# Three edits of a hybrid block on one Trainium2 core: the scan's chunk boundaries, the shared expert's chunks, and a quarter of the lane one-hots

## The chip, the cores and the metric

The kernel runs on one core of a Trainium2 chip. The metric is the device time of one execution in microseconds (us). Engines: TensorE (PE, its weight loads PEld), VectorE (DVE), ScalarE (ACT), GpSimd (POOL) and SyncE (SP), which work side by side and meet at semaphores.

## What is computed

The input is 8 sequences of 256 tokens of width 128, so 2048 rows. Four stages follow each other, each added to the rows:

```python
x = x + mamba(_layernorm(x))     # conv of 4 taps, dt, B, C, scan over 256 steps, gate silu(z), projection
x = x + moe(_layernorm(x))       # a shared expert for all rows + 2 of 8 experts a row
x = x + attention(_layernorm(x)) # 16 heads of width 8, causal
x = x + moe(_layernorm(x))       # the same weights again
```

The scan, for 256 channels and 16 states, and the experts:

```python
h = h * exp(A * dt_t) + xc_t * B_t * dt_t ;  y_t = sum(h * C_t)      # over the 16 states
y = (y + x_conv * D) * silu(z) ;  out = residual + y @ W_out
out = silu(xf @ Ws1 + bs1) @ Ws2 + bs2                               # the shared expert
for e in range(8): out += w_e[:, None] * (silu(xf @ We1[e] + be1[e]) @ We2[e] + be2[e])
```

## The kernel before

Everything stays in SBUF. Rows are cut into 4 chunks of 512. The order of work is written out by hand for each engine; an engine runs its own list in order, and semaphores tie the lists.

**The scan.** A chunk has 8 groups (`NP`), 32 in all (`NG2`); the loop variable `g` counts them, `c` is the chunk and `m` the group in it. A group holds two states for both halves of the channels, so four scans `u` of 128x512.

- VectorE runs, for each group, `scan(g, 0)` to `scan(g, 2)`, an input product (`inputs`, L1613), `scan(g, 3)` (L1625) and the second input product. Each scan of the next group writes the buffer of the same `u`, so it waits for the state sum that read it.
- ScalarE makes decays (L1449), the spread rows of C (L1456) and scaled copies for turned inputs (L1474).
- GpSimd multiplies each scanned state by C (L1323).
- TensorE spreads rows of B and C over the partitions (L1795, L1803), turns inputs (L1823) and sums the states into banks 4 and 5 with an identity (`sum_state`, L1832). In its list a group is: spread B for the group after, sum 0, spread C, sum 1, turn, sum 2, turn, spread C, sum 3.

At a chunk's end, `gate_y` (L1632, VectorE) takes the sums out of banks 4 and 5 into `ybuf`, GpSimd multiplies them by the gate (L1329), `project_y` (TensorE, L1839, 16 products into bank 7) projects them and `residual` (VectorE, L1644) adds them to the rows. The first sum of a new chunk overwrites its bank, so it waits for `gate_y`. For a chunk `c - 1` VectorE calls `gate_y` after all of group `m == 0` of chunk `c`, and `residual` after group `m == 1`. GpSimd's two gate products come after the same group's state products, and `project_y` stands in TensorE's list inside that group too:

```python
                if c and m == 0:
                    gate_y(c - 1)
                if c and m == 1:
                    residual(c - 1)
```

GpSimd also makes the step sizes (`step_size`, L1297, two sums a chunk, before groups 1 and 2 of the chunk before) and the step inputs (`step_input`, L1302, before groups 3 and 4).

**An FFN** (run twice, `k` is 0 or 1). Rows are normalised, turned and routed. The shared expert's first layer of chunk `c` is four products of 512 columns (`shared1`, L693), its Silu is ScalarE's `shared` (L410), its second layer 32 products of 128 columns (`shared2`, L702), its sum onto the rows VectorE's `add_shared` (L571). Routing gives each of the 4096 row copies a block and a lane in sorted order. VectorE writes 32 one-hots of the lanes, 128x128 in bf16 (L565), announced in four parts by `lo`; ScalarE and GpSimd scale the block one-hots (L430, L470); TensorE multiplies the two in 64 small products (`slots`, L736), VectorE reads the table of rows from bank 6 (L582), and GpSimd starts the gathers with it (L457). VectorE then works out which expert each item has (L586 to L600) and copies the first weights (L608).

The expert loop has 39 items (`NB`) of 128 rows. TensorE, for item `n`: turn the gathered rows of `n + 2` (L753), first layer of `n + 1` (L763), second layer of `n` (L772). ScalarE takes the turned rows out (L415) and applies Silu (L422); VectorE copies weights (L608) and adds results (L615, L619); GpSimd gathers and scatters (L457, L463). After the loop the results come back by DMA (L493) and are combined with the rows (L667).

The shared chunks stand in TensorE's list thus: 0 and 1 beside the routing, `shared1(2)` ahead of `slots`, `shared2(2)` behind them, one product of `shared1(3)` in each of items 12 to 15 (`LAST = 3 * WR`), and `shared2(3)` behind the loop:

```python
            shared1(2)
            for r in range(4):
                slots(r)
            shared2(2)
```

## Time and profile before

| | us |
|---|---|
| median of 3 timed runs (lowest, highest) | 753.0 (752.35, 753.09) |
| the profiled execution | 745.3 |
| its span | 743.5 |
| busy: TensorE, VectorE, ScalarE, GpSimd | 647.6, 540.6, 483.7, 399.7 |
| mean granted clock of TensorE | 0.942 of 2.4 GHz |

In the span's time the set-up ends at about 64 us, the scan runs to 271, the first FFN to 410, attention to 608, and the second FFN to the end. In the rows below a line L is a line of the kernel before; a row's first number is its start in us of the span. "Idle before" is how long the engine stood before the row, and the arrow names what ended that.

### The profile page before, as it was taken

How to read it: one execution, taken by the hardware profiler on the slowest of the kernel's cores; microseconds unless marked ns; L12 is line 12 of the kernel's file. 1: busy time of each engine (PE TensorE's matmuls, PEld its weight loads, DVE VectorE, ACT ScalarE, POOL GpSimd, SP SyncE). 2: the span in 40 equal slices, each digit the busy share in tenths (PEclk: the TensorE clock that was granted, in tenths of full speed). 3: DMA queues.
4: the chain of work that ended last, by engine and by line, in shares of the span. 5: the costliest groups of instructions: out<-in, count | busy, mean ns of one | idle time of the engine just before them, and what ended most of it. 6: DMA issues, size and time to landing. Idle time of an engine off the chain costs nothing.

```text
span 743.5 us, 14374 instructions
## 1 busy us (share of the span) xinstructions
PE 647.6 (87%) x4493; PEld 457.7 (62%) x4493; DVE 540.6 (73%) x1289; ACT 483.7 (65%) x1219; POOL 399.7 (54%) x390
## 2 busy tenths in 40 slices
PE   4898997898898968999994798999999959899990
PEld 2356454454444425789994566666666646798990
DVE  5985997997997994855554688777777856754555
ACT  6778995896895866267663466766566554367660
POOL 3926998997996872277772121112221002477760
PEclk9995999999998999999998599999999989999996
DMA  6900000000000002011114000000000011111115
GB/s 160 277 1 0 1 2 0 0 2 1 0 0 2 1 5 110 4 55 52 50 52 135 1 1 1 2 1 2 1 2 1 2 48 67 30 54 49 54 45 173
DMA packets 24851, 26.85 MB, mean 36 GB/s; under 512 B 5605, under 2 KB 17434, under 8 KB 24778
## 3 DMA queue, kind: packets, MB, share of 16 engines
q1 hardware_dynamic: 20458, 17.29, 7.6%
q0 software_dynamic: 4320, 8.64, 3.9%
q8 instruction: 39, 0.64, 0.4%
q14 instruction: 34, 0.28, 0.1%
HBM read 16.48 MB, written 9.44 MB: 35 GB/s over the span
## 4 chain that ended last, share of the span: by engine, by line
PE 51%; DVE 12%; DMA 2%; ACT 2%; issue 2%; POOL 1%; DVEq 0%; SPq 0%; POOLq 0%
PE banks L763 10%; PE banks L772 9%; PE banks L1103 7%; PE banks L1136 3%; PE banks L1832 3%; PE banks L1117 3%; PE banks L1108 3%; PE banks L693 2%; PE banks L702 2%; DMA arena<-results 2%; DVE X L667 1%; DVE conv L1625 1%; DVE st_six L281 1%; PE banks L1124 1%; DVE arena L940 1%
## 5 line engine op out<-in xcount | busy, mean ns | idle before, releaser
L1323 POOL TENSOR_TENSOR conv<-conv,bcr 128x512 f32<-128x512 f32 x128 | 160.0, 1271 | 28.7 <-DVE conv L1625 27.3
L1625 DVE TENSOR_TENSOR_SCAN conv<-decay,banks 128x512 f32<-128x512 f32 x128 | 149.3, 1204 | 16.7 <-PE banks L1832 9.3
L1832 PE MATMUL banks<-conv,ident 128*128 128x512 f32 x256 | 140.6, 632 | 15.3 <-DVE xnT L1632 11.0
L863 ACT ACTIVATE arena<-banks,ngm 128x128 f32<-128x128 f32 (+1 forms) x256 | 86.6, 422 | 69.4 <-DVE ngm L933 69.4
L422 ACT ACTIVATE conv<-banks,arena 128x128 f32<-128x128 f32 x240 | 68.5, 369 | 35.8 <-PE banks L763 35.1
L1033 POOL TENSOR_SCALAR arena<-arena,own 128x256 f32<-128x256 f32 x28 | 25.3, 920 | 111.0 <-ACT arena L889 111.0
L1449 ACT ACTIVATE decay<-arena,Am 128x510 f32<-128x510 f32 x128 | 84.8, 713 | 0.0
L772 PE MATMUL banks<-we,conv 128*128 (+1 forms) x624 | 82.8, 276 | 0.8 <-ACT conv L422 0.7
L457 POOL DMA_INDIRECT arena<-rows_x,trow x64 | 63.4, 991 | 33.2 <-issue 16.1
L463 POOL DMA_INDIRECT results<-arena,trow x64 | 66.0, 1031 | 23.1 <-issue 14.6
L772 PEld LDWEIGHTS banks<-we,conv 128*128 128x128 f32 x624 | 75.9, 192 | 1.4 <-ACT conv L422 1.4
L1832 PEld LDWEIGHTS banks<-conv,ident 128*128 128x128 f32 x256 | 43.8, 196 | 46.6 <-POOL conv L1323 28.1
L763 PE MATMUL banks<-arena 128*128 (+1 forms) x480 | 65.2, 280 | 1.8 <-DVE arena L608 1.8
L1103 PE MATMUL banks<-arena 32*128 32x128 f32 (+1 forms) x512 | 62.4, 364 | 2.5 <-DVE arena L926 2.5
L763 PEld LDWEIGHTS banks<-arena 128*128 128x128 f32 x480 | 59.9, 196 | 4.0 <-DVE arena L608 2.1
L1456 ACT ACTIVATE bcr<-banks 128x512 f32<-128x512 f32 x64 | 37.7, 588 | 36.3 <-PE banks L1803 35.8
L619 DVE SCALAR_TENSOR_TENSOR arena<-banks,rows_in,arena 128x128 f32 (+1 forms) x78 | 27.4, 351 | 41.0 <-PE banks L772 40.5
L932 DVE TENSOR_REDUCE ngm<-banks 128x2 f32<-128x256 f32 x64 | 27.1, 423 | 39.4 <-PE banks L1108 39.4
L1474 ACT ACTIVATE xpad<-D,BT 128x256 f32<-128x256 f32 x128 | 54.3, 500 | 0.0
L1823 PEld LDWEIGHTS banks<-ident,xpad 128*128 128x128 f32 x256 | 32.3, 144 | 31.1 <-issue 27.0
L1613 DVE TENSOR_TENSOR banks<-banks,arena 128x512 f32<-128x512 f32 x64 | 43.4, 678 | 2.4 <-PE banks L1795 2.1
L1103 PEld LDWEIGHTS banks<-arena 32*128 32x128 f32 x512 | 35.5, 195 | 15.3 <-issue 12.1
(255 smaller groups left out, 1253.6 us busy)
## 6 DMA issues: line engine op xcount, KB each, us to landing
rows_x<-D SPq DMA_DIRECT2D x16, 256.0 KB, 2.3
arena<-results SPq DMA_DIRECT2D x8, 512.0 KB, 6.8
we<-in_L_ffn_We SPq DMA_DIRECT2D x1, 2048.0 KB
we<-in_L_ffn_We SPq DMA_DIRECT2D x8, 256.0 KB
X<-in_L_attn_a_x SPq DMA_DIRECT2D x4, 256.0 KB, 3.9
arena<-rows_x,trow POOLq DMA_INDIRECT x64, 2.5
results<-arena,trow POOLq DMA_INDIRECT x64
out<-X SPq DMA_DIRECT2D x4, 256.0 KB, 2.3
```

The source lines that it names most:

```text
L422: last = nc.scalar.activation(hbT[:, n % WR, b, :], bank[2 + n % 2][:, b * P:(b + 1) * P], ACT.Silu, bias=wst[n % WR][:, FI + b:FI + b + 1])
L457: nc.gpsimd.indirect_dma_start(xrow[:, u, :], None, rows_x[k], bass.IndirectOffsetOnAxis(ap=trow[:, n:n + 1], axis=0))\
L463: nc.gpsimd.indirect_dma_start(results, bass.IndirectOffsetOnAxis(ap=trow[:, n:n + 1], axis=0), yall[:, tile(n)], None, bounds_check=2 * T ...
L763: last = nc.tensor.matmul(bank[2 + n % 2][:, b * P:(b + 1) * P], wst[n % WR][:, b * P:(b + 1) * P], xall[:, tile_of(at_expert[n], n)], sta ...
L772: last = nc.tensor.matmul(bank[4 + n % 2][:, 0:C], hbT[:, n % WR, b, :], flat[:, expert(at_expert[n], W1 + b * C, C)], start=(b == 0), sto ...
L863: last = nc.scalar.activation(PR[:, t % 2, j, at:at + kw], score_bank(t, j)[:, at:at + kw], ACT.Exp, bias=ngm[:, t % 2, h, qt, w:w + 1])
L1103: nc.tensor.matmul(score_bank(t, j)[:, P * qt:P * qt + P * (qt + 1)], qm[r, b % 2, g, qt * P:(qt + 1) * P], kT[r, b % 2, 0:P * (qt + 1)], ...
L1323: nc.gpsimd.tensor_tensor(hst[:, u, :], hst[:, u, :], Csb[:, i % 2, :], ALU.mult).then_inc(m3_hc, 1)
L1449: nc.scalar.activation(decay[:, u, :, 1:S], dt_[:, h, cols(c)].rearrange("p (b t) -> p b t", b=BPC)[:, :, 1:S], ACT.Exp, scale=Am[:, h, n: ...
L1474: last = nc.scalar.activation(bdx[:, g % 2, q, :], dtxT[:, c % 2, q, :], ACT.Copy, scale=BT[:, c * CT + q, n:n + 1])
L1625: nc.vector.tensor_tensor_scan(hst[:, u, :], decay[:, u, :, :].rearrange("p b t -> p (b t)"), src[:], 0.0, ALU.mult, ALU.add).then_inc(m3_ ...
L1832: nc.tensor.matmul(bank[4 + h][:], ident[:], hst[:, u, :], start=(m == 0 and u < 2), stop=(m == NP - 1 and u >= 2)).then_inc(m3_ns, 1)
```

## The change

Scan, on VectorE: the first half of `gate_y` is called after `scan(g, 1)` of the new chunk's first group, the second after `scan(g, 2)`; `residual` moves from group `m == 1` to `m == 4`. On GpSimd: the two gate products become `gated`, ahead of groups 1 and 2; the step sizes of chunk 2 go ahead of groups 5 and 7 of chunk 0, those of chunk 3 ahead of group 6 of chunk 1 and group 0 of chunk 2. On TensorE: `project_y` is done in two halves, in groups `m` 2 and 3.

FFN: `shared1(2)` and `shared2(2)` leave the place around `slots`. One of their pieces is done after each of items 2 to 5 and 7 to 10, those of chunk 3 after items 18 to 21 and 23 to 26. Both chunks use bank 6 for the first layer and bank 7 for the second, and a first-layer product waits for the Silu of the one before. `add_shared(2)` comes after item 12 and `add_shared(3)` after item 28. Of each 16 one-hots VectorE makes 12; ScalarE makes the other four as relu(1 - |lane - column|), with four Abs and one Relu of 512 columns.

```diff
-        LAST = 3 * WR
+        MID, LAST = 2, 18
+        apart_b = ybuf[:, 1, :].bitcast(BF16).rearrange("p (s n j) -> p s n j", s=2, n=4)
         def sum_bank(c):
-            return bank[(4, 5, 7, 6)[c]]
+            return bank[(4, 5, 7, 7)[c]]
         def shared_bank(c, b):
-            return bank[b if c < NCH - 1 else 6 + b % 2][:]
+            return bank[b if c < 2 else 6][:]
...
             a.wait_ge(f["nx"], 2 + k * RUN["nx"])
+            for r in range(2):
+                for n in range(4):
+                    at = 16 * r + 12 + n
+                    last = nc.scalar.activation(apart_b[:, r, n, :], lanes[:], ACT.Abs, scale=-1.0, bias=lane[:, at:at + 1])
+                last.then_inc(f["ab"], 1)
             nc.scalar.activation(inb_id[:, :, 0, :], inb, ACT.Copy, scale=p32[:, 0:1]).then_inc(f["nx"], 1)
-            for b in range(NI):
-                shared(2, b)
+            for r in range(2):
+                a.wait_ge(f["ab"], r + 1 + k * RUN["ab"])
+                nc.scalar.activation(lane1[:, 16 * r + 12:16 * r + 16, :], apart_b[:, r, :, :], ACT.Relu, scale=-1.0,
+                                     bias=one_t[:, 0:1]).then_inc(f["la"], 1)
...
+                if MID <= n < MID + NI:
+                    shared(2, n - MID)
                 if LAST <= n < LAST + NI:
-                    shared(NCH - 1, n - LAST)
+                    shared(3, n - LAST)
...
             for n in range(2 * NT):
-                last = nc.vector.tensor_scalar(lane1[:, n, :], lanes_b[:], lane[:, n:n + 1], None, ALU.is_equal)
+                if n % 16 < 12:
+                    last = nc.vector.tensor_scalar(lane1[:, n, :], lanes_b[:], lane[:, n:n + 1], None, ALU.is_equal)
...
-                if n == 2 * WR:
+                if n == MID + NI + CT + 2:
                     add_shared(2)
+                if n == LAST + NI + CT + 2:
+                    add_shared(3)
...
                 for b in bs:
-                    if c == NCH - 1 and b == 1:
-                        pe.wait_ge(f["x"], NCH - 1 + k * RUN["x"])
-                    if c == NCH - 1 and b >= 2:
-                        pe.wait_ge(f["h"], c * NI + b - 1 + k * RUN["h"])
-                    elif 0 < c < NCH - 1:
-                        pe.wait_ge(f["h"], (c - 1) * NI + b + 1 + k * RUN["h"])
+                    if c >= 2:
+                        pe.wait_ge(f["h"], c * NI + b + k * RUN["h"])
+                    elif c == 1:
+                        pe.wait_ge(f["h"], b + 1 + k * RUN["h"])
...
                 pe.wait_ge(f["lo"], r + 1 + k * RUN["lo"])
+                if r % 2:
+                    pe.wait_ge(f["la"], r // 2 + 1 + k * RUN["la"])
...
-            shared1(2)
             for r in range(4):
                 slots(r)
-            shared2(2)
...
                 layer2(n)
+                if MID <= n < MID + NI:
+                    shared1(2, (n - MID,))
+                if MID + NI + 1 <= n < MID + NI + 1 + CT:
+                    shared2(2, (n - (MID + NI + 1),))
                 if LAST <= n < LAST + NI:
-                    shared1(NCH - 1, (n - LAST,))
-            shared2(3)
+                    shared1(3, (n - LAST,))
+                if LAST + NI + 1 <= n < LAST + NI + 1 + CT:
+                    shared2(3, (n - (LAST + NI + 1),))
...
+            def gated(c, h):
+                pool.wait_ge(m3_ya, 2 * c + h + 1 + 2)
+                nc.gpsimd.tensor_tensor(ybuf[:, h, :], ybuf[:, h, :], zs[:, h, cols(c)], ALU.mult).then_inc(m3_y, 1)
...
                 if c == 1 and m in (1, 3):
-                    step_input(c, m // 2)
-                if 1 < c < NCH and m in (1, 2):
-                    step_size(c, m - 1)
+                    step_input(1, m // 2)
+                if c == 1 and m in (5, 7):
+                    step_size(2, m // 6)
+                if c > 1 and m in (1, 2):
+                    gated(c - 2, m - 1)
                 if 1 < c < NCH and m in (3, 4):
                     step_input(c, m - 3)
+                if c == 2 and m == 6:
+                    step_size(3, 0)
+                if c == 3 and m == 0:
+                    step_size(3, 1)
...
                 scan(g, 1)
+                if c and m == 0:
+                    gate_y(c - 1, (0,))
                 scan(g, 2)
+                if c and m == 0:
+                    gate_y(c - 1, (1,))
...
-                if c and m == 0:
-                    gate_y(c - 1)
-                if c and m == 1:
+                if c and m == 4:
                     residual(c - 1)
...
-                if c and m == 0:
-                    project_y(c - 1)
+                if c and m in (2, 3):
+                    project_y(c - 1, (2 * m - 4, 2 * m - 3))
```

In GpSimd's part of this diff `c` is one higher than the group's chunk.

## Rows read from the trace of the kernel before

**Rows 1.** The page's chain that ended last: share of the span by engine.

```profile
PE 51%; DVE 12%; DMA 2%; ACT 2%; issue 2%; POOL 1%; DVEq 0%; SPq 0%; POOLq 0%
```

**Rows 2.** Timeline of VectorE in the scan (start us, us, engine, line, operation, tiles, shape, count).

```profile
108.71 3.43 DVE L1625 TENSOR_TENSOR_SCAN conv<-decay,banks 128x512 f32<-128x512 f32 x3
...
114.35 3.43 DVE L1625 TENSOR_TENSOR_SCAN conv<-decay,banks 128x512 f32<-128x512 f32 x3
...
119.99 1.40 DVE L1632 SCALAR_TENSOR_TENSOR xnT<-arena,Dv,banks 128x512 f32<-128x512 f32 x2
...
131.82 0.68 DVE L1644 TENSOR_TENSOR X<-banks,X 128x512 f32<-128x512 f32 x1
...
166.64 3.43 DVE L1625 TENSOR_TENSOR_SCAN conv<-decay,banks 128x512 f32<-128x512 f32 x3
...
218.90 3.43 DVE L1625 TENSOR_TENSOR_SCAN conv<-decay,banks 128x512 f32<-128x512 f32 x3
...
266.27 4.54 DVE L1625 TENSOR_TENSOR_SCAN conv<-decay,banks 128x512 f32<-128x512 f32 x4
```

**Rows 3.** Timeline of the scan, TensorE's rows ([idle before <- releaser]).

```profile
120.78 1.13 PE L1832 MATMUL banks<-conv,ident 128*128 128x512 f32 x2 [3.66 <-DVE xnT L1632]
...
147.63 1.12 PE L1832 MATMUL banks<-conv,ident 128*128 128x512 f32 x2 [0.76 <-POOL conv L1323]
...
152.63 0.38 PE L1795 MATMUL banks<-BCs,sel 128*128 128x512 bf16 x1
...
176.75 1.95 PE L1839 MATMUL banks<-wboT,xnT 128*128 128x128 f32 x16
```

**Rows 4.** Chain of waits in the first expert loop (start us, us, what).

```profile
321.97 0.89 PE banks L763 x8
...
323.86 0.89 PE banks L763 x8
...
344.61 0.86 PE banks L693 x2
```

**Rows 5.** Timeline of the first FFN's head, all engines.

```profile
303.93 7.00 DVE L565 TENSOR_SCALAR arena<-lanes_b,lane 128x128 bf16<-128x128 bf16 x32
...
304.05 1.15 ACT L430 ACTIVATE arena<-arena,p 128x1024 bf16<-128x1024 bf16 x1 [5.32 <-DVE arena L562]
...
310.29 1.75 PE L736 MATMUL banks<-arena 128*128 128x32 bf16 x64
...
311.89 3.82 PE L702 MATMUL banks<-w,decay 128*128 128x128 f32 x32
...
312.15 0.19 DVE L582 TENSOR_SCALAR trow<-banks 128x32 uint32<-128x32 f32 x1 [0.79 <-PE banks L736]
...
318.31 1.16 PE L763 MATMUL banks<-arena 128*128 128x128 f32 x8 [0.91 <-DVE arena L608]
```

**Rows 6.** Timeline of the first FFN's end, all engines.

```profile
394.14 0.98 POOL L463 DMA_INDIRECT results<-arena,trow  x1 [0.63 <-DVE arena L615]
...
396.10 3.74 PE L702 MATMUL banks<-w,xpad 128*128 128x128 f32 x32
...
404.99 2.19 DVE L667 SCALAR_TENSOR_TENSOR X<-arena,wk,X 128x128 f32<-128x128 f32 x8 [4.35 <-DMA arena<-results]
```

**Rows 7.** Timeline of GpSimd in the scan.

```profile
146.30 9.98 POOL L1323 TENSOR_TENSOR conv<-conv,bcr 128x512 f32<-128x512 f32 x8
```

**Rows 8.** Chain of waits at the first FFN's start.

```profile
285.06 1.66 ACT D L320 x4
```

**Rows 9.** Busy us (count) of PE, PEld, DVE, ACT, POOL; then granted clock, DMA share, GB/s.

```profile
318.00:320.00 2.00, 1.69 (x14) 1.59 (x15) 1.32 (x5) 0.49 (x2) 1.39 (x3) 1.00 0.15 45
...
644.00:645.00 1.00, 1.00 (x5) 1.00 (x6) 0.68 (x2) 0.00 (x0) 0.92 (x1) 0.53 0.24 66
```

**Rows 10.** Chain of waits at the second expert loop's start.

```profile
643.98 2.03 PE banks L763 x8
...
648.77 0.89 PE banks L763 x8
```

More of the change, by code:

```diff
@@ L347, in hybrid_block_kernel @@
         FS = {q: sem(f"f_{q}") for q in (
-            "st", "sv", "tr", "xt", "r1", "r1s", "lg", "g", "ge", "ga", "mk", "pf", "nx", "lo", "ic", "tr_i", "eb", "rm", "xw",
+            "st", "sv", "tr", "xt", "r1", "r1s", "lg", "g", "ge", "ga", "mk", "pf", "nx", "lo", "la", "ab", "ic", "tr_i", "eb", "rm", "xw",
             "l1", "h", "l2", "x", "bt", "bx", "wc", "b1", "bh", "b2", "by", "zy", "so", "dn",
             *(f"ld{u}" for u in range(UB)), *(f"yl{c}" for c in range(NCH)))}
-        RUN = dict(st=NCH, tr=NCH, xt=NCH, r1=1, r1s=1, lg=1, g=2 * NT + 38, ge=3, ga=3, mk=1, pf=2, nx=4, lo=4, ic=1,
+        RUN = dict(st=NCH, tr=NCH, xt=NCH, r1=1, r1s=1, lg=1, g=2 * NT + 38, ge=3, ga=3, mk=1, pf=2, nx=4, lo=4, la=2, ab=2, ic=1,
                    tr_i=1, eb=1, rm=1, xw=32 * NCH, l1=NCH * NI, h=NCH * NI, l2=NCH, x=NCH, yl=16, bt=NQ,
@@ L649, in ffn_vector @@
             then(nc.vector.tensor_tensor(wk[:, 2, :], wk[:, 3, :], wk[:, 1, :], ALU.mult))
-            add_shared(3)
             assert g[0] == (k + 1) * RUN["g"], g[0] - k * RUN["g"]
@@ L685, in shared1, with shared2 @@
             def shared1(c, bs=range(NI)):
+                if c == 2 and bs[0] == 0:
+                    pe.wait_ge(f["tr_i"], (k + 1) * RUN["tr_i"])
                 for b in bs:
-                    if c == NCH - 1 and b == 1:
-                        pe.wait_ge(f["x"], NCH - 1 + k * RUN["x"])
-                    if c == NCH - 1 and b >= 2:
-                        pe.wait_ge(f["h"], c * NI + b - 1 + k * RUN["h"])
-                    elif 0 < c < NCH - 1:
-                        pe.wait_ge(f["h"], (c - 1) * NI + b + 1 + k * RUN["h"])
+                    if c >= 2:
+                        pe.wait_ge(f["h"], c * NI + b + k * RUN["h"])
+                    elif c == 1:
+                        pe.wait_ge(f["h"], b + 1 + k * RUN["h"])
                     nc.tensor.matmul(shared_bank(c, b), w1[:, b * P:(b + 1) * P], xT[:, c * CW:(c + 1) * CW],
                                      start=True, stop=True).then_inc(f["l1"], 1)
-            def shared2(c):
-                pe.wait_ge(f["h"], c * NI + NI + k * RUN["h"])
-                if c == NCH - 1:
-                    pe.wait_ge(f["tr_i"], (k + 1) * RUN["tr_i"])
-                for n in range(CT):
+            def shared2(c, ns=range(CT)):
+                if ns[0] == 0:
+                    pe.wait_ge(f["h"], c * NI + NI + k * RUN["h"])
+                    if c == NCH - 1:
+                        pe.wait_ge(f["x"], NCH - 1 + k * RUN["x"])
+                for n in ns:
                     for b in range(NI):
@@ L704, in shared2 @@
                                                 start=(b == 0), stop=(b == NI - 1))
-                last.then_inc(f["l2"], 1)
+                if ns[-1] == CT - 1:
+                    last.then_inc(f["l2"], 1)
             for c in range(NCH):
@@ L751, in turn @@
                 else:
-                    pe.wait_ge(f["h"], (NCH - 1) * NI + k * RUN["h"])
+                    pe.wait_ge(f["h"], 2 * NI + k * RUN["h"])
                 nc.tensor.transpose(bank[n % 2][:, 0:P], xrow[:, n % UB, 0:C], ident[:]).then_inc(f["bt"], 1)
@@ L1323, in _ @@
                     nc.gpsimd.tensor_tensor(hst[:, u, :], hst[:, u, :], Csb[:, i % 2, :], ALU.mult).then_inc(m3_hc, 1)
-                if g and g % NP == 0:
-                    c = g // NP - 1
-                    for h in range(2):
-                        pool.wait_ge(m3_ya, 2 * c + h + 1 + 2)
-                        nc.gpsimd.tensor_tensor(ybuf[:, h, :], ybuf[:, h, :], zs[:, h, cols(c)], ALU.mult)\
-                            .then_inc(m3_y, 1)
             pool.wait_ge(st_tab, 16 * 7)
@@ L1626, in scan, with gate_y @@
                                              0.0, ALU.mult, ALU.add).then_inc(m3_sc, 1)
-            def gate_y(c):
-                for h in range(2):
+            def gate_y(c, hs=range(2)):
+                for h in hs:
                     v.wait_ge(m3_ns, (c + 1) * 2 * NS - 1 + h + NR)
@@ L1833, in sum_state, with project_y @@
                                  stop=(m == NP - 1 and u >= 2)).then_inc(m3_ns, 1)
-            def project_y(c):
+            def project_y(c, ns=range(CT)):
                 pe.wait_ge(m3_y, 2 * c + 2)
-                for n in range(CT):
+                for n in ns:
                     for h in range(2):
@@ L1840, in project_y @@
                                                 wboT[:, 2 + h, :], start=(h == 0), stop=(h == 1))
-                last.then_inc(m3_o, 1)
+                if ns[-1] == CT - 1:
+                    last.then_inc(m3_o, 1)
             spread_b(0)
```

## The prediction

> **What bounds the kernel now.** I read the page's chain first: the reader sees that TensorE carries half of what ended last and VectorE an eighth [rows 1]. That is an average over stages with different limits, so I went by stage, in order of time.
>
> In the scan VectorE sets the pace. Group 7 starts at 108.71 and group 8 at 114.35, so a group costs 5.64 us and a chunk of eight 45.12. Between chunk starts, however, lie 166.64 - 114.35 = 52.29 and 218.90 - 166.64 = 52.26 us; the last chunk's first seven groups take 266.27 - 218.90 = 47.37 where 7 x 5.64 is 39.48. So each boundary costs 7.17, 7.14 and 7.89 us. VectorE's own work in it is two gate operations (1.40) and one residual (0.68), 2.08 in all. The rest, 5.1, 5.1 and 5.8, together 16.0, is VectorE waiting [rows 2]. TensorE's row shows why: its first state sum of group 8 stood 3.66 us, until VectorE's first gate operation, because that operation comes only after the whole group's scans and empties the bank [rows 3].
>
> In an expert loop TensorE is the bound, and has no hole. The chain goes from one item's first layer at 321.97 to the next one's at 323.86: 1.89 us, which two layers of 0.89 and a turn of 0.11 fill. A shared first-layer product stands in this chain with its full 0.86 [rows 4]. Between the slots and the loop VectorE's routing arithmetic is the bound, and there TensorE computes shared chunk 2's second layer (311.89 to 315.71) for nothing before the first item at 318.31 [rows 5]. Chunk 3's second layer (396.10 to 399.84) stands after the loop, beside the last scatter and the reload of the results, for which VectorE waits until 404.99: also for nothing [rows 6].
>
> **The scan's boundaries.** The change issues the first gate operation after group 8's second scan and the second after the third. What each waits for is the previous chunk's last state sums, which run about 1.1 to 2.3 us into group 8, so neither should wait. TensorE's sum then starts about 3 us into the group instead of 6.4, and the 3.66 us stall goes. What is late next is GpSimd and TensorE together. A GpSimd product takes 9.98 / 8 = 1.25 us [rows 7]. Groups 9 and 10 now carry one gated product each and 11 and 12 one step input each: five products, 6.24 us in a group of 5.64. Group 9's first product starts some 0.7 us late, behind the first gated one, and group 10's 1.35 late. TensorE needs 5.00 us from a group's first state sum (147.63) to the row broadcast for the group after next (152.63) [rows 3]; counted from the group's start, that sum may be 0.9 us late before VectorE's next input product waits. In groups 10 and 11 half a projection stands in this sequence as well; sixteen products take 1.95 us, so a half takes 0.95 [rows 3]. Late in group 10: 1.35 + 0.95 - 0.9 = 1.4; in group 11 a further 0.95 less the slack of 0.4: 0.55. So about 2.0 us of waiting stay at each boundary. The gain is 3.1 + 3.1 + 3.8 = 10.0. Against it stand the four step-size sums of chunks 2 and 3, moved to groups 5, 7, 14 and 16: each delays GpSimd by 1.25, and in three of these groups that costs about 0.3 as TensorE's turns stand in the same group, 0.9 in all. The one in group 16 lies under the gate. The residual moves to group 12 at its old 0.68; the next user of its bank comes in group 13 and does not wait. Scan: **-9.1 us**. Ends: all of the waiting goes, -16.0; or twice the late time that I reckon stays, about -4.
>
> **The head of each FFN.** VectorE's 32 one-hots take 7.00 us, from 303.93 to 310.93; 24 of them take some 1.3 to 1.75 less. TensorE started the slots at 310.29, after shared1(2); the last of them ends at 312.04 and the slot table is read at 312.15 [rows 5]. With shared1(2) gone, TensorE is free at 307.0 and the slots wait for ScalarE. There the trace shows no Abs; the nearest row is four 128x128 activations from SBUF in 1.66 us [rows 8], so eight take 3.32, from 304.05 to 307.4. Behind them in ScalarE's queue stands the 1.15 us copy for which all slots wait, now until 308.5, and then two Relu of 512 columns, 0.6 each by half of that copy, to 309.7 [rows 5]. VectorE's last one-hot is ready at 309.2 to 309.65, so the last 16 slot products (1.75 / 4) end at about 310.45 instead of 312.04: **-1.6 us** for each FFN, as VectorE's routing and GpSimd's gathers hang on the table alike. Ends: -2.1 (Abs at once, VectorE's one-hots bind), and 0 (Abs twice as dear).
>
> The Trainium skill says in "ScalarE: Activation LUTs", section "Table sets: the hidden batching unit", that cheap functions, abs and relu among them, are in every table set. By that rule no table load stands between these and the Silu before and after; no run here shows Abs.
>
> **The expert loop.** Into TensorE's full sequence come four first-layer products of chunk 2, 4 x 0.86 = 3.44, and the second layers of chunks 2 and 3; a chunk's 32 second-layer products take 3.74 with their drain, some 3.57 in a row without it, two chunks 7.15 [rows 4, 6]. Together **+10.6 us** per FFN. Of this only the 3.44 was on TensorE's path to the slots before, and its removal is already in the head; the 3.82 beside VectorE's routing and the 3.74 beside the DMAs at the end were free. Chunk 3's first-layer products move from items 12-15 to 18-21 at the same price. ScalarE's extra Silu (0.7 an item) has room, as it works 1.4 us an item; VectorE's added sum of 0.6 also. GpSimd's scatters don't hide it: near the end one waits for VectorE's result, 0.63 us [rows 6]. If that queue were late, part would be covered; this is rival B.
>
> **TensorE's clock.** In the second FFN the gap before the first item was followed by granted clock 0.53, near 1.2 of 2.4 GHz, and the stretch from the first item's first layer to the third's took 648.77 - 643.98 = 4.79 us; in the first FFN at full clock it took 321.97 - 318.31 = 3.66 [rows 4, 5, 9, 10]. Now TensorE has nothing from 310.5 to the first item at about 316.7 in both FFNs, so I take the low level in both: **+1.1 us** in the first FFN, nothing in the second.
>
> The Trainium skill ("TensorE: Matmul & The Clock Gate", section "Part 1: The HAM clock gate") has an idle array fall to half clock until it has been busy again. The trace agrees in the second FFN (0.53) and not in the first (full clock after 2.6 us that held only two turns). By the rule the first FFN pays too, by the first FFN's row it would not: 1.1 us between them.
>
> **Sum.** Scan -9.1; first FFN -1.6 + 10.6 + 1.1 = +10.1; second -1.6 + 10.6 = +9.0. Together +10.0. The profiled execution took 745.3 us (span 743.5 and 1.8 around it) and would take 755.3. The median of the timed runs is 753.0, 7.7 above it; nothing says where those 7.7 lie, so I carry the difference over: 763.0.
>
> **Rivals.**
> B. *GpSimd's queue ends the loop.* It issues 64 gathers and scatters a loop, about 1.3 us each, 83 us beside TensorE's 77.7. In the profile it has caught up three scatters before the end [rows 6]. If the timed runs' 7.7 us lie there, TensorE's work hides behind as much: +10.0 - 7.7 = +2.3, 755.3 us. Chance 0.10.
> C. *Faster: the loop takes the shared work in.* If TensorE had holes between the weight loads of an item, the added pieces would cost little. Then it is -9.1 - 3.2 + 1.1 = -11.2, 741.8 us. It decides from the point where a loop adds less than 5.6 instead of 10.6. For it: ends of products are modelled. Against it: 0.86 for each shared product already in the loop, and 1.89 that 0.89 + 0.89 + 0.11 fill. Chance 0.06.
> D. *The scan wins nothing*, as the halves of the projection and the gated products between groups 9 and 12 hold up VectorE as long as the stall did: +19.1, 772.1 us. For it: both engines have under 0.7 us of slack a group. Against it: the stall is one long serial chain, the new lateness is spread. Chance 0.05.
> E. *Abs needs another table than Silu*: the change is then not what it says, the slots come later than before. Two loads before the copy and the loop cost some 2.6 a head: +5.2, 768.2 us. Chance 0.05.
> A, the forecast, has the remaining 0.74.
>
> **How the numbers follow.** Low end of A: -16.0 + 2 x (10.6 - 2.1) = +1.0, 754; high end: -4 + 22.3 = +18.3, 771. Eight times in ten I expect 755.2 to 769, which holds B's and E's values and leaves out C, D and the corners where both ends meet. What this kernel's measurement can tell from no change is 0.2%, 1.5 us. Faster: C and a corner, 0.07. Within 0.2%: B's low edge, 0.03. Slower: 0.90.
>
> **What would show it.** Scan: chunk starts some 49.2 us apart, TensorE's sum of groups 8, 16 and 24 without a stall over 1 us, GpSimd back to back over groups 9 to 12, and waits of VectorE for the row broadcast in groups 12 and 13. Head: table read 1.6 us earlier after the one-hot's start, no table load. Loop: items of 2.75 us where a piece stands, sixteen of them, 1.9 elsewhere, and 88 us from the first item to the last. A hole of 6 us on TensorE before the loop with half clock behind it. I am wrong if the loop keeps its 78 us, or if the chunks stay 52 us apart.

## The result and the profile after

The changed kernel takes **760.3 us** (median of 6 runs, 758.1 to 761.7); the kernel before, timed beside it, 752.8 (6 runs, 746.8 to 755.9). The ratio is 1.0104, 95% interval 1.0065 to 1.0144: 7.8 us slower, by the interval 4.9 to 10.8. The forecast was 763.0, in a range from 755.2 to 769. The profiled execution took 760.9 us (span 759.1).

The page of the changed kernel, section 4, the chain that ended last by engine:

```profile
PE 64%; DVE 18%; ACT 6%; issue 5%; POOL 4%; DMA 3%; DVEq 0%; SPq 0%; POOLq 0%; ACTq 0%
```

TensorE's share has gone from 51% [rows 1] to 64%: its work has come onto the path.

**By stage.** All from the start of one thing to the start of the next, in us. The third column is another profile of the kernel before, taken in the experiments below; it is needed because the first one, 745.3 us, was quicker than most executions.

| stage | before | before, again | after |
|---|---|---|---|
| set-up, to the scan's group 0 | 65.2 | 67.7 | 68.1 |
| groups 0 to 8 (first chunk) | 49.2 | 49.7 | 50.2 |
| groups 8 to 31 | 151.9 | 152.0 | 140.9 |
| group 31 to the first FFN's one-hots | 37.7 | 39.5 | 38.2 |
| one-hots to first item, first FFN | 14.4 | 14.4 | 12.6 |
| first item to last result, first FFN | 78.0 | 78.9 | 89.7 |
| last result to second FFN's one-hots (attention) | 233.3 | 235.9 | 236.0 |
| one-hots to first item, second FFN | 14.3 | 14.3 | 12.5 |
| first item to last result, second FFN | 79.0 | 78.0 | 89.9 |
| last result to the end | 20.6 | 19.9 | 20.9 |
| span | 743.5 | 750.5 | 759.1 |

Three stages moved beyond what one kernel's own profiles differ by: the scan's boundaries by -11, each head (one-hots to first item) by -1.8, each loop by +11 to +12.

**The scan.** Timeline of VectorE in the changed kernel (start us, us, engine, line, operation, tiles, shape, count, and in brackets the idle time before it with what ended it):

```profile
118.31 2.32 DVE L1647 TENSOR_TENSOR_SCAN conv<-decay,banks 128x512 f32<-128x512 f32 x2
120.54 0.72 DVE L1654 SCALAR_TENSOR_TENSOR xnT<-arena,Dv,banks 128x512 f32<-128x512 f32 x1
...
122.31 0.72 DVE L1654 SCALAR_TENSOR_TENSOR xnT<-arena,Dv,banks 128x512 f32<-128x512 f32 x1
...
139.48 1.22 DVE L1647 TENSOR_TENSOR_SCAN conv<-decay,banks 128x512 f32<-128x512 f32 x1 [0.62 <-PE banks L1856]
141.15 0.70 DVE L1635 TENSOR_TENSOR banks<-banks,arena 128x512 f32<-128x512 f32 x1 [0.45 <-PE banks L1819]
...
147.30 0.70 DVE L1635 TENSOR_TENSOR banks<-banks,arena 128x512 f32<-128x512 f32 x1 [0.40 <-PE banks L1819]
...
149.62 0.68 DVE L1666 TENSOR_TENSOR X<-banks,X 128x512 f32<-128x512 f32 x1
```

Group 8 starts at 118.31 and has its gates behind the second and the third scan; neither waits. VectorE's remaining waits come 21 to 29 us later, in groups 11 and 12, 1.47 us in these rows, and all for TensorE: one for a state sum (L1856), two for the row broadcast (the spread row of B, L1819). Group 16 starts at 167.52 and group 24 at 216.34: chunks of 49.21 and 48.82 us where [rows 2] had 52.29 and 52.26. Timeline of TensorE there, its first state sum behind the first gate:

```profile
123.09 1.12 PE L1856 MATMUL banks<-conv,ident 128*128 128x512 f32 x2 [0.43 <-DVE xnT L1654]
...
128.69 1.13 PE L1856 MATMUL banks<-conv,ident 128*128 128x512 f32 x2 [0.66 <-POOL conv L1352]
```

The stall of 3.66 us [rows 3] is 0.43 now. What binds instead is GpSimd, on which every item follows the one before without a gap, the gated products (L1326) and the step inputs (L1321) among them:

```profile
126.15 1.26 POOL L1326 TENSOR_TENSOR xnT<-xnT,arena 128x512 f32<-128x512 f32 x1
127.38 4.96 POOL L1352 TENSOR_TENSOR conv<-conv,bcr 128x512 f32<-128x512 f32 x4
132.30 1.26 POOL L1326 TENSOR_TENSOR xnT<-xnT,arena 128x512 f32<-128x512 f32 x1
133.53 4.96 POOL L1352 TENSOR_TENSOR conv<-conv,bcr 128x512 f32<-128x512 f32 x4
138.46 1.25 POOL L1321 TENSOR_TENSOR arena<-arena 128x512 f32<-128x512 f32 x1
```

TensorE's clock changed at the boundaries too. The windows (busy us and count of PE, PEld, DVE, ACT, POOL; then the granted clock, DMA share, GB/s) show the first boundary, above in the kernel before, below in the changed one:

```profile
122.00:125.00 3.00, 3.00 (x9) 1.83 (x9) 2.11 (x2) 1.81 (x3) 3.00 (x4) 0.50 0.00 0
```

```profile
124.00:132.00 8.00, 6.99 (x26) 3.19 (x25) 8.00 (x9) 6.79 (x13) 7.09 (x6) 1.00 0.00 0
```

In the kernel before the clock was at half for 3.4, 3.4 and 6.8 us at its three boundaries; in the changed kernel it is full from 78 to 269 us.

**The head and the loop's start.** Timeline of the first FFN's head, all engines, to hold beside [rows 5]:

```profile
297.43 5.70 DVE L576 TENSOR_SCALAR arena<-lanes_b,lane 128x128 bf16<-128x128 bf16 x24
297.55 2.45 ACT L434 ACTIVATE xnT<-lanes,lane 128x128 bf16<-128x128 f32 x8 [5.33 <-DVE arena L572]
299.90 1.13 ACT L436 ACTIVATE arena<-arena,p 128x1024 bf16<-128x1024 bf16 x1
300.94 1.32 ACT L439 ACTIVATE arena<-xnT,one_t 128x512 bf16<-128x512 bf16 x2
301.09 1.25 PE L752 MATMUL banks<-arena 128*128 128x32 bf16 x32 [0.57 <-ACT arena L436]
302.54 1.25 PE L752 MATMUL banks<-arena 128*128 128x32 bf16 x32 [0.20 <-DVE arena L576]
303.90 0.19 DVE L593 TENSOR_SCALAR trow<-banks 128x32 uint32<-128x32 f32 x1 [0.34 <-PE banks L752]
308.42 0.93 PE L767 MATMUL banks<-ident,arena 128*128 128x128 f32 x2 [4.63 <-DMA arena<-rows_x,trow]
310.07 2.08 PE L777 MATMUL banks<-arena 128*128 128x128 f32 x8 [0.72 <-DVE arena L619]
```

The slot table is read 6.47 us after the one-hots' start, where it was 312.15 - 303.93 = 8.22. From 303.8 on TensorE has nothing for 4.63 us, and the first item's first layer takes 2.08 instead of 1.16. The windows say why:

```profile
302.00:304.00 2.00, 1.51 (x46) 1.20 (x42) 1.63 (x12) 0.26 (x1) 0.00 (x0) 0.81 0.03 8
304.00:308.00 4.00, 0.00 (x0) 0.00 (x0) 3.83 (x12) 0.00 (x0) 2.47 (x3) 0.50 0.08 20
...
313.00:314.00 1.00, 1.00 (x9) 1.00 (x8) 0.03 (x1) 0.61 (x4) 0.70 (x2) 0.76 0.25 74
314.00:316.00 2.00, 2.00 (x20) 2.00 (x19) 0.83 (x3) 1.42 (x6) 1.70 (x2) 1.00 0.21 66
```

The clock falls to half (1.2 of 2.4 GHz) at 303.2, while the last slot products still run, and stays there until the first item is through. Chain of waits of the changed kernel in the loop, to hold beside [rows 4]:

```profile
316.75 0.89 PE banks L777 x8
317.64 0.89 PE banks L786 x8
318.54 0.86 PE banks L705 x2
...
319.51 0.89 PE banks L777 x8
...
331.46 0.89 PE banks L715 x8
```

An item with a piece of chunk 2 takes 319.51 - 316.75 = 2.76 us, one without 1.89. There is not one hole of TensorE in this chain to take the added products.

### The profile page after: what moved, and what is told of

It is laid out like the page before. It is cut to its first block, busy times and chain, and to the rows that moved or that the text cites. A ratio compares the mean times of both kernels' runs of the same rounds, so it can differ in the third digit from the quotient of the medians.

```text
span 759.1 us, 14369 instructions
## 1 busy us (share of the span) xinstructions
PE 652.1 (86%) x4480; PEld 459.2 (60%) x4493; DVE 538.5 (71%) x1273; ACT 494.3 (65%) x1239; POOL 396.5 (52%) x390
## 4 chain that ended last, share of the span: by engine, by line
PE 64%; DVE 18%; ACT 6%; issue 5%; POOL 4%; DMA 3%; DVEq 0%; SPq 0%; POOLq 0%; ACTq 0%
PE banks L777 10%; PE banks L786 9%; PE banks L1856 9%; PE banks L1122 7%; PE banks L1155 3%; POOL conv L1352 3%; DVE conv L1647 3%; PE banks L1136 3%; PE banks L1127 3%; PE banks L705 2%; PE banks L1847 2%; PE banks L715 2%; PE banks L1755 2%; DMA arena<-results 2%; DVE arena L576 1%
## 5 line engine op out<-in xcount | busy, mean ns | idle before, releaser
L1856 PE MATMUL banks<-conv,ident 128*128 128x512 f32 x256 | 137.6, 619 | 10.0 <-POOL conv L1352 7.6
L882 ACT ACTIVATE arena<-banks,ngm 128x128 f32<-128x128 f32 (+1 forms) x256 | 86.9, 423 | 71.0 <-DVE ngm L952 71.0
L1856 PEld LDWEIGHTS banks<-conv,ident 128*128 128x128 f32 x256 | 42.1, 191 | 44.2 <-POOL conv L1352 34.4
L777 PE MATMUL banks<-arena 128*128 (+1 forms) x480 | 66.8, 284 | 1.5 <-DVE arena L619 1.5
L1478 ACT ACTIVATE bcr<-banks 128x512 f32<-128x512 f32 x64 | 37.7, 589 | 21.9 <-PE banks L1827 11.7
```

The costliest lines, as they stand in the source:

```text
L777: last = nc.tensor.matmul(bank[2 + n % 2][:, b * P:(b + 1) * P], wst[n % WR][:, b * P:(b + 1) * P], xall[:, tile_of(at_expert[n], n)], sta ...
L882: last = nc.scalar.activation(PR[:, t % 2, j, at:at + kw], score_bank(t, j)[:, at:at + kw], ACT.Exp, bias=ngm[:, t % 2, h, qt, w:w + 1])
L1856: nc.tensor.matmul(bank[4 + h][:], ident[:], hst[:, u, :], start=(m == 0 and u < 2), stop=(m == NP - 1 and u >= 2)).then_inc(m3_ns, 1)
```

## The experiments

**The kernel before, once more.** No edit.

> The kernel before, unchanged, profiled a second time. Its first profile (745.3 us, mean granted clock 0.942) lies 7.5 us under the median of the timed runs (752.8). Theory: the rest is TensorE at half clock, mostly at the start of attention, where the first profile has full clock again at 427 us and the changed kernel's only at 436; then this profile, if it comes out near 753, shows a mean clock near 0.93 and the same scan and loop lengths (151.9 us from group 8 to group 31, 78 us a loop). Rival: the rest lies in the expert loops, in GpSimd's queue; then a loop is 3 to 4 us longer than 78 at full clock.

752.3 us (one run). The third column of the table is this profile. Its 7.0 us over the first one's span lie in the set-up (2.5), behind the scan (1.9), in the attention (2.6), and some in the first chunk; the two loops together take 156.9 in both. The mean clock is 0.931, as the theory had it. Two of the stretches go with it: behind the scan and at the attention's start it is at half for 6.8 us longer each than in the first profile. The set-up's 2.5 us do not: around its end the clock is at half for 17.1 us in both. So GpSimd's queue does not end the loop, and rival B has lost its ground. The half clock at the loop's start is chance in this kernel: here the first FFN had it (0.52 in 323 to 325, loop 78.9) and the second not (78.0), the other way round than in [rows 9].

**The scan's part alone.** The diff's hunks on the scan (gates, gated products, step sizes, halves of the projection, residual), FFNs as before.

> Only the scan's part of the change: gate_y after the second and third scan, gated products before groups 1 and 2, residual in group 4, projection in halves, step sizes moved. Theory: -10.0 us (as in the changed kernel's profile: -11.0 from group 8 to group 31 and +1.0 in chunk 0), 743 of 753. Rival, that a shorter scan is given back by a clock that then falls elsewhere: -5 or less.

741.07 us, before 751.07, ratio 0.9881 (0.9808 to 0.9954): -10.0 us. Groups 8 to 31 take 140.9 us, as in every later run with this part.

**The loop's part alone.** The pieces of chunks 2 and 3 in the loop, one-hots and scan as before.

> Only the shared chunks' part: chunks 2 and 3 in the expert loop, all 32 one-hots on VectorE, the old scan. Theory: each loop +10.6, each head -0.7 (the last one-hot binds the slots, at 310.9 instead of 310.3), half clock before the first loop +1.1: +20.9, 774. Rival B, GpSimd's queue ends the loop of the timed runs: +14 or less, 767. Rival C, holes in the loop: near 0.

775.01 us, ratio 1.033 (1.0254 to 1.0406): +24 us, interval 19 to 30. The loops take 89.7 and 90.6 us. Rival C, a loop with room in it, is out.

**The gates alone.**

```diff
                 scan(g, 1)
+                if c and m == 0:
+                    gate_y(c - 1, (0,))
                 scan(g, 2)
+                if c and m == 0:
+                    gate_y(c - 1, (1,))
...
-                if c and m == 0:
-                    gate_y(c - 1)
```

> Of the scan's part only VectorE's order: the two gate operations after the second and third scan of a chunk's first group; GpSimd's gate products after that group's own four products, the whole projection and the residual where they were. Theory: the 3.7 us stall of TensorE's first state sum goes, but TensorE then stands before the projection for GpSimd's gate products (until about 10.3 us into the group), so chunk starts are some 51 us apart instead of 52.3. Rival: the place of VectorE's gate alone makes the gain; then they are 49.2 apart as in the changed kernel.

754.3 us (one run): nothing won, and chunks of 54.2 and 54.5 us instead of 52.3. Timeline of TensorE and, below it, of VectorE at the first boundary:

```profile
121.60 1.13 PE L1834 MATMUL banks<-conv,ident 128*128 128x512 f32 x2 [0.43 <-DVE xnT L1632]
127.18 3.68 PE L1841 MATMUL banks<-wboT,xnT 128*128 128x128 f32 x16 [4.45 <-POOL xnT L1329]
```

```profile
132.25 1.22 DVE L1625 TENSOR_TENSOR_SCAN conv<-decay,banks 128x512 f32<-128x512 f32 x1 [6.16 <-PE banks L1834]
```

The stall on the gate is gone here too, 0.43 us. But TensorE goes on only to the projection, and waits 4.45 us for GpSimd's gated products, which still stand behind group 8's four; the projection then runs at a lowered clock (3.68 us, [rows 3] has 1.95 for the same sixteen), and VectorE stands 6.16 us. My expectation was wrong in size and in sign. The gates give nothing while gated products and projection stand where they stood. The other two moves were not run without the gates.

**The changed kernel with chunk 3's second layer behind the loop again.**

```diff
-                if LAST + NI + 1 <= n < LAST + NI + 1 + CT:
-                    shared2(3, (n - (LAST + NI + 1),))
+            shared2(3)
...
-                if n == LAST + NI + CT + 2:
-                    add_shared(3)
+            add_shared(3)
```

> The changed kernel with one part put back: chunk 3's second layer stands behind the expert loop again instead of in items 23 to 26, and its sum before the combination. Theory (a piece in a loop in which TensorE has no hole costs its full length, behind the loop it lies under the scatter and the reload): -3.6 in each loop, -7.1 in all, 753 of 760. Rival B (GpSimd's queue ends the loops): 0 to -3. A second rival: the 3.6 us turn up again behind the loop, as the results' combination waits for the sum: 0.

752.51 us (10 runs), ratio 1.0 (0.9966 to 1.0034): 7.8 us less than the changed kernel, against this kernel's ratio of 1.0104. Each ratio is known to some 0.4%, so this difference to some 4 us. The loops take 86.9 and 86.3 us, 2.8 and 3.6 less than in the changed kernel, for a second layer of 3.57; behind the loop the time to the end is not longer (20.1 us, 20.9 in the changed kernel). So a second layer in the loop costs nearly its full length, and behind it nothing that shows.

**Chunk 2 in the hole before the loop.** Scan and one-hots as changed; all of chunk 2 between slots and first item, chunk 3 as before the change.

```diff
-            shared1(2)
             for r in range(4):
                 slots(r)
-            shared2(2)
+            shared1(2)
+            shared2(2, (0, 1))
...
+            turn(0)
+            turn(1)
+            shared2(2, (2, 3))
...
-            turn(0)
-            turn(1)
```

> The scan's part and ScalarE's one-hots kept; of the shared chunks nothing in a loop that was not there before. Chunk 2's first layer comes after the slots instead of ahead of them and its second layer behind it, the first two turned tiles between its halves, so the 7 us fill TensorE's hole before the first item; chunk 3 as in the kernel before. Theory: from the kernel before, scan -10, each head -1.7 + 1.0 (TensorE is then free about 1 us after the first weights are), and the clock does not fall before the loops, -1 in the second: about -12.4, 740. Rival: the fill delays the gathers' turns or VectorE, and the heads lose 2 or more: 746.

741.34 us (0.9841, 0.9787 to 0.9895). By the medians it is as fast as the scan's part alone; by the ratios it is 3.0 us faster, with intervals that overlap. The stages decide: heads and loops of both FFNs together take 187.0 us here and 184.6 in the scan's part alone, so the earlier slot table brings nothing here. Timeline of TensorE in the first FFN:

```profile
303.45 1.24 PE L750 MATMUL banks<-arena 128*128 128x32 bf16 x32 [0.19 <-DVE arena L576]
304.53 5.24 PE L704 MATMUL banks<-SQ,w 128*128 128x512 f32 x8
310.56 2.05 PE L713 MATMUL banks<-w,decay 128*128 128x128 f32 x16 [0.78 <-ACT decay L411]
...
314.45 1.06 PE L777 MATMUL banks<-arena 128*128 128x128 f32 x8
```

The table is read at 304.8 and the first item starts at 314.45, 9.6 us later where [rows 5] has 6.2: it waits for TensorE itself. The filling is 3.4 + 0.8 + 3.6 us and two turns at full clock, some 8, so 1.9 too long: in the second FFN, with the first layer's products in 3.68 us, the item starts 8.1 us behind the table. In the first FFN they ran in 5.24, as the granted clock fell at 304.3, during the last slots, and was 0.57 over the next 2 us.

**The same, VectorE making all one-hots.**

> As e6_gap, with all 32 one-hots on VectorE: what ScalarE's quarter is worth once TensorE does not come late to the slots. Theory: the last one-hot is ready 1.1 to 1.3 us later, and the slots, the table and the first item with it: +1.0 for each FFN, +2.1 on e6_gap. Rival: the 1 us for which TensorE is late to the first item hides it: +0.

743.57 us (0.987, 0.9823 to 0.9917), 2.2 more than the run above, as expected, but it does not price ScalarE's quarter by itself. In the profiles the table is read 1.3 us later in each head, and the heads are 2.3 and 3.0 us longer, as the clock was at half for longer: chunk 2's first layer took 6.26 and 5.38 us, where the run above has 5.24 and 3.68. The attention, which the edit does not touch, was 2.2 us shorter.

**Chunk 3 wholly behind the loop, on top of the filled hole.**

```diff
-                if LAST <= n < LAST + NI:
-                    shared1(NCH - 1, (n - LAST,))
+            shared1(3)
             shared2(3)
```

> As the run before, and chunk 3's first layer too goes behind the loop, ahead of its second layer: no shared piece in a loop. Theory: 4 x 0.86 less in each loop, -6.9 from the run before, 733; if TensorE being busy 3.5 us longer also keeps its clock up at the start of attention (half clock for 12 to 17 us in the profiles so far), up to 5 more. Rival: the longer tail (some 8 us of layer 1, Silu and layer 2) ends after the results are back and delays the combination: -3 or less.

736.95 us (0.9788, 0.9741 to 0.9836), 4.4 less, where 6.9 was expected. ScalarE's Silus of chunk 3 moved behind the loop with the products. The loops fall to 74.4 and 74.8 us; 39 items of 1.89 are 73.7. The loops give 7.2; 1.6 of it comes back between the second FFN's last result and the end. The clock at the attention's start was at half for 24 to 34 us in the profiles before this one, not for the 12 to 17 of the expectation; here it was 27. Timeline of VectorE:

```profile
386.52 0.35 DVE L630 SCALAR_TENSOR_TENSOR arena<-banks,rows_in,arena 128x128 f32<-128x128 f32 x1 [0.77 <-PE banks L786]
392.65 0.29 DVE L653 TENSOR_REDUCE gsum<-w_nat 128x16 f32<-128x128 f32 x1 [5.78 <-ACT wk L456]
...
395.74 2.19 DVE L678 SCALAR_TENSOR_TENSOR X<-arena,wk,X 128x128 f32<-128x128 f32 x8 [0.16 <-DMA arena<-results]
```

The wait for the reload (4.35 us in [rows 6]) is down to 0.16: VectorE's weights come from ScalarE behind the chunk's Silus, and end just with the reload. By these rows the place behind the loop is full; more was not tried.

**The scan's part, the old head, chunk 3 behind the loop.**

> The scan's part of the change alone (741.07 us), with the head of the kernel before, and chunk 3's first and second layer both behind the expert loop. Theory (a first-layer product costs its 0.86 us only inside the loop; behind it, beside the scatters and the reload, it is nearly free): twice 3.4 us less in the loops, some of it given back at the end; the same move brought 4.4 us from the kernel with the filled hole (741.34 to 736.95), so 736.7 us here. Rival 1 (all of the loop's 3.4 us is kept): 734.2. Rival 2 (what leaves the loop comes back whole behind it): 741.

734.01 us (0.9778, 0.9737 to 0.9819), 7.1 less than the scan's part alone, as by rival 1. In the profiles the loops give 4.9 of it (75.4 and 75.5 us, where the scan's part alone has 77.8 and 78.0), although both start at half clock here and neither did there; the end is not longer. The rest lies in stages that the edit does not touch.

**The same with ScalarE's quarter, and chunk 2's first layer split around the slots.**

```diff
-            shared1(2)
+            shared1(2, (0, 1))
             for r in range(4):
                 slots(r)
+            shared1(2, (2, 3))
             shared2(2)
```

> As the run before it, with ScalarE's quarter of the one-hots, and two of chunk 2's four first-layer products ahead of the slots and two behind. Theory (the earlier slot table was eaten in the kernel with the filled hole by TensorE's half clock, which followed the stretch in which it had only the short slot products; with 1.7 us of full-width products ahead of the slots the clock stays up): the table is read 1.6 to 1.7 us earlier in each FFN, the granted clock stays at 1.00 around the slots, and the first item follows the table by 6.1 us as in the kernel before; 736.7 - 3.3 = 733.4 us. Rival (the first item waits for something that does not follow the table, or the clock falls all the same): 736.7, with the first item more than 7 us behind the table.

**730.30 us** (0.9741, 0.9689 to 0.9793), 3.7 less. Timeline of TensorE in the first FFN, and the windows around the slots:

```profile
300.76 1.88 PE L704 MATMUL banks<-SQ,w 128*128 128x512 f32 x4
302.48 1.75 PE L750 MATMUL banks<-arena 128*128 128x32 bf16 x64
304.08 1.96 PE L704 MATMUL banks<-SQ,w 128*128 128x512 f32 x4
306.82 3.84 PE L713 MATMUL banks<-w,decay 128*128 128x128 f32 x32 [0.78 <-ACT decay L411]
...
311.23 1.13 PE L778 MATMUL banks<-arena 128*128 128x128 f32 x8 [0.35 <-DVE arena L619]
```

```profile
302.00:304.00 2.00, 2.00 (x63) 1.62 (x62) 1.93 (x14) 1.81 (x4) 0.00 (x0) 1.00 0.03 8
304.00:306.00 2.00, 2.00 (x14) 0.74 (x10) 1.62 (x5) 0.69 (x1) 0.63 (x1) 1.00 0.00 0
```

The slots run without a wait, the clock stays at 1.00 (in the second FFN too), and chunk 2's second layer ends just before the first item. That starts 6.9 us behind the table (304.3), not 6.2, but the item itself then has full clock: from the one-hots' start to the last result it is 88.1 us in both FFNs, where the run before it has 89.8.

**On top of that, TensorE kept busy behind the first FFN.**

```diff
+            if k == 0:
+                hold(pe, 6, 2)
+        def hold(pe, n, to):
+            for _ in range(n):
+                nc.tensor.matmul(bank[to][:], ident[:], w1[:], start=True, stop=True)
...
             queries_keys(0)
+            hold(pe, 2, 0)
             scores(0, 0)
```

> As the run before it, with six 512-column float32 products of no use on TensorE behind the first FFN's last one (some 5.2 us in a hole of 6.1), and two more between the attention's first product and its first scores (a hole of 2.45). They go to banks that are overwritten; the output is the same. Theory (the hole lets the granted clock fall to 0.50, and from there some 22 us of attention run at half clock): the clock stays at 1.00 from the loop's end on, the attention's stretch of 16.5 us in which TensorE is busy without a break takes 9 to 12 us, and the time is 5 to 8 us less than the run before it, some 727 us. Rival 1 (there VectorE or ScalarE is as slow as TensorE at half clock): no more than 2 us less. Rival 2 (the products hold up the attention's own first ones): more.

**728.88 us** (0.9701, 0.9658 to 0.9745), only 1.4 less, where I had expected 5 to 8. Windows of this kernel:

```profile
396.00:400.00 4.00, 3.28 (x8) 1.14 (x6) 3.57 (x20) 0.74 (x3) 0.36 (x1) 1.00 0.79 288
...
404.00:408.00 4.00, 2.72 (x21) 1.48 (x21) 2.81 (x8) 1.26 (x3) 1.56 (x3) 0.96 0.01 2
408.00:412.00 4.00, 3.74 (x20) 2.71 (x18) 1.78 (x5) 2.64 (x8) 0.00 (x0) 0.50 0.01 4
412.00:416.00 4.00, 4.00 (x20) 2.97 (x19) 2.65 (x5) 1.75 (x6) 0.00 (x0) 0.50 0.00 0
416.00:420.00 4.00, 4.00 (x39) 2.56 (x40) 2.72 (x8) 2.10 (x7) 0.00 (x0) 0.76 0.00 0
```

The products did hold the clock over the hole and the attention's first 7 us. Then it fell all the same, with TensorE busy 2.72 of 4 us on scores, and stayed at 0.50 for 10.2 us, where the run before it has 20.5. The stretch from the last result to the second FFN's one-hots is 232.6 us, 1.9 less than in the run before it.

**The changed kernel with such products in its holes:** five between slots and first item, fourteen behind the first FFN, two ahead of the scores.

> The changed kernel, with the same products of no use: five in each FFN between the slots and the first item (4.3 us in a hole of 4.6), fourteen behind the first FFN (12 us in a hole of 13.8), two ahead of the attention's first scores. Theory (the hole before the loop costs each FFN 1.1 us by the half clock that follows it; the hole behind the first FFN costs 5 to 8): 760.3 - 2.2 - 6.5 = 751.6 us, and the stretch from the first item's first layer to the first result is 1.1 us shorter in both FFNs. Rival (half clock costs nothing there, as GpSimd's and VectorE's chains stand behind it): 760.

754.87 us (10 runs), ratio 1.0041 (1.0013 to 1.007): by the ratios 4.7 us less than the changed kernel, where 8.7 were expected; the difference is known to some 4 us. From the first layer of the first item to the first result it is 3.6 us in both FFNs, where the changed kernel has 4.7 and 4.6. Windows in the first FFN:

```profile
306.00:308.00 2.00, 2.00 (x3) 0.71 (x3) 1.93 (x6) 0.00 (x0) 1.07 (x1) 0.50 0.00 0
308.00:310.00 2.00, 2.00 (x5) 0.89 (x4) 1.90 (x7) 0.00 (x0) 1.46 (x2) 0.80 0.18 43
310.00:312.00 2.00, 1.92 (x6) 0.68 (x5) 0.99 (x2) 0.15 (x1) 1.39 (x2) 1.00 0.20 55
```

The clock had fallen at the slots here as well (305.4, the last slot ends at 305.7), and it was full again ahead of the first item, behind the five products. The half clock costs 1.0 to 1.2 us a loop. The attention's stretch is 231.6 us, 4.4 less than in the changed kernel's profile. In the two profiles with such products the clock is at half for 10.2 us at the attention's start and the stretch takes 231.6 and 232.6 us; in the twelve without them it is 20.5 to 34.1 us and 233.1 to 237.0. So the products do shorten it, but by how much within these 4 us is open.

## Why the forecast held, and where its terms were off

The forecast's sum was +10.0 us; measured are +7.8 (4.9 to 10.8). The touched stages of the two profiles, the first one of the kernel before and the changed kernel's, add up to +9.1: groups 0 to 31 -10.0, heads -3.5, loops with their clock +22.6. By its terms:

**Scan, forecast -9.1, measured -10.0 alone (3.5 to 14.4) and -11 from group 8 to 31 in each profile** (the first chunk gives some 0.5 back on the mean). The serial chain was as told: stall of 3.66 down to 0.43, GpSimd back to back, the waits late. The waits were in groups 11 and 12, where 12 and 13 were forecast, and the longest, 0.62 us, was for a state sum and not for the row broadcast.

The waiting that stays was mis-sized. The first whole chunk took 49.21 us where 49.2 was forecast, but that is luck: group 15 took 6.02 us instead of 5.64, behind the step size ahead of group 14, and the 49.2 had left the step sizes out. Without that 0.38 the boundary's waiting is 49.21 - 0.38 - 45.12 - 2.08 = 1.6 us for the forecast's 2.0. The second whole chunk (48.82) gives 1.6 as well, and the last boundary 42.89 - 39.48 - 2.08 = 1.3, so that it gave 47.37 - 42.89 = 4.5 instead of 3.8. The step sizes' 0.9 was nearly right: the ones ahead of groups 5 and 14 cost 0.3 and 0.4 us in the group behind, in each of the ten profiles with the scan's part, and those ahead of groups 7 and 16 nothing.

One cause is not in the prediction at all. Of what it calls VectorE's waiting, a part was TensorE at half clock behind the stall: in all four profiles without the whole scan's part (the one of the gates alone among them) the clock falls at each of the three boundaries, in none of the ten with it at any. In the loop's part alone, whose scan is the old one, the clock was at half for 6.8 us at the first boundary instead of 3.4, and that chunk took 53.06 us instead of 52.29. An estimate from this difference, 0.8 us for each 3.4 at half clock, gives the clock some 3 of the 11 us; no run separates it from the stall.

**Head, forecast -1.6 each, measured -1.8 in both** (table read 1.75 earlier). The size was near, its cause not quite: eight Abs took 2.45 us, not 3.32, and what the last slots waited for was VectorE's 24 one-hots (5.70 us, [0.20 <-DVE]), not ScalarE; these two had been forecast to end within half a microsecond of each other. The sum was also loose by 0.3: a last quarter of slots (0.44) behind the Relu at 309.7 ends at 310.1, and 310.45 was used. No table load stands between Abs, copy and Relu, so rival E is out. The Trainium skill's rule in "ScalarE: Activation LUTs", section "Table sets: the hidden batching unit", that cheap functions are in every table set, agrees with it.

**Loop, forecast +10.6 each.** The first went from 78.0 to 89.7, which is 10.6 and 1.1 for the clock; the second from 79.0, half clock in it, to 89.9, 10.9. The loop's part alone gave +24 us, the forecast of it 20.9, inside its interval. Taking a second layer out again gave back 7.8 us for 7.1. Rivals B and C fall with the chain that has no hole and with GpSimd, which at the loop's end waits 0.81 us for VectorE at one scatter after another.

**Clock, forecast +1.1 in the first FFN only.** Both FFNs of the changed kernel pay 1.0 to 1.2, shown by the kernel with the held clock. Two things in this step failed. I took it that the kernel before's second FFN always pays and its first never; with the same head the profiles show the second (the first profile), the first (the profile taken again), both (the old head with chunk 3 behind the loop) or neither (the scan's part alone), so of two payments after the change up to two are new. And I gave TensorE's empty stretch before the first item as the cause. In the second FFN the clock did fall in it, 2.5 us behind the slots; in the first it fell half a microsecond before the slots ended. By the Trainium skill ("TensorE: Matmul & The Clock Gate", section "Part 1: The HAM clock gate") it is an idle array that falls to half clock. The second FFN agrees with that; in the first TensorE was busy for 1.51 of the 2 us in which the clock fell.

**The 7.7 us carried over.** By the profile taken again they lie in set-up, behind the scan and in the attention, stages that the change does not touch, and they belonged to the first profile's execution: the changed kernel's profile, 760.9, is at its median, 760.3. The forecast of its profile, 755.3, was therefore 5.6 too low, while the median was forecast 2.7 too high.

**Rival D** falls with the scan's part alone. What the prediction did not see is that its two halves need not go together: the same -10.0 us, with the pieces of the loop put where TensorE is free, makes 730.3 us, by the ratios 27 under the changed kernel.

## What to carry over

Work that leaves a gap beside another engine for a loop in which its engine has no hole costs its full length; before moving it, ask where that engine idles in the chain of waits, and fit the pieces to that length, since a filling up to 1.9 us too long lost what it was to win. Where a wait goes round three engines (gate on VectorE, gated product on GpSimd, projection on TensorE), look at all three orders before changing one: here the gate's alone only moved the stall. And take a second profile of the unchanged kernel before reading a few microseconds between two profiles as the change's.

## What the runs showed of the hardware

- TensorE's granted clock also fell while it worked. In seven profiles the 64 slot products of 32 columns have waits of 0.2 to 0.7 us ahead of them or among them and no 512-column product just ahead; in nine of their 14 heads the clock fell during the slots or within 0.1 us of their end. In the other seven, with 512-column products just ahead and no wait among the slots, it fell there in none of 14. In the attention's start it fell to 0.50 with TensorE busy 2.72 of 4 us, although the hole before had been filled.
- The same code at the same place had half clock in one execution and full clock in the next; a loop differed by 0.9 us with it. The stretch from the first FFN's last result to the second's one-hots took 233.3 and 235.9 us in two profiles of the kernel before.
- The 38 us from group 31 to the first FFN's one-hots were the same work in all fourteen profiles. They took 37.7 us with the clock at half for 6.8 us in them, 38.2 to 39.4 with 10.2, and 39.5 to 39.7 with 13.7.
- ScalarE's 128x128 Abs from SBUF, float32 to bf16, with a bias by lane, took 0.30 us each in a row of eight (2.45 us); the nearest row before, four in 1.66 us [rows 8], had 0.42.
